# The attention stage's ten steady turns: five passes of a loop, or straight code

### What does this kernel compute?

```python
def _L0_attn_ref(x, Wq, bq, Wk, bk, Wv, bv, Wo, bo):
    b, s, d = x.shape
    h, hd = (NUM_HEADS, HEAD_DIM)
    ...
    q = split_heads(x @ Wq + bq)
    k = split_heads(x @ Wk + bk)
    v = split_heads(x @ Wv + bv)
    scores = jnp.einsum('bhqd,bhkd->bhqk', q, k) / math.sqrt(hd)
    ...
    scores = jnp.where(causal[None, None], scores, jnp.asarray(-10000.0, scores.dtype))
    probs = jax.nn.softmax(scores, axis=-1)
    ctx = jnp.einsum('bhqk,bhkd->bhqd', probs, v)
    ctx = ctx.transpose(0, 2, 1, 3).reshape(b, s, d)
    return ctx @ Wo + bo
...
    probs = jax.nn.softmax(logits.astype(jnp.float32), axis=-1)
    top_w, top_idx = jax.lax.top_k(probs, TOP_K)
    top_w = top_w / jnp.sum(top_w, axis=-1, keepdims=True)
    ...
    h = jax.nn.silu(jnp.einsum('td,edf->tef', x, w1)) * jnp.einsum('td,edf->tef', x, w3)
    out_e = jnp.einsum('tef,efd->ted', h, w2)
    out = jnp.einsum('ted,te->td', out_e, combine)
...
x = _layernorm(x + _L0_attn_ref(x, ...), axis=-1)
x = _layernorm(x + _L0_ffn_ref(x, ...), axis=-1)
```

### What does the change do?

The turns from -1 to 17 are all written out, with a constant counter and without the loop. Each engine's program in the attention stage becomes longer by eight turns.

```diff
 def turns(eng, B, body):
 
-    first = 3
-    pairs = (B - 3 - first) // 2
-    for c in range(-1, first):
-        body(Turn(0, c, B))
-    with eng.Fori(0, pairs) as j:
-        for c in (first, first + 1):
-            body(Turn(j, c, B, steady=True))
-    for c in range(first + 2 * pairs, B + 2):
+    for c in range(-1, B + 2):
         body(Turn(0, c, B))
```

### Where does the old version spend its time?

The page is one execution under the profiler, slowest core; times in us unless marked ns, Lnnn a source line. Parts: engine busy times, 40 slices in busy tenths (PEclk is TensorE's granted clock), DMA queues, the critical chain, the costliest instruction groups (busy, mean ns, idle before and its releaser), DMA issues. The chain is left out here.

```text
span 1280.3 us, 33729 instructions
## 1 busy us (share of the span) xinstructions
PE 1021.3 (80%) x10838; PEld 719.1 (56%) x10961; DVE 793.6 (62%) x2071; ACT 701.0 (55%) x1452; POOL 517.1 (40%) x532
## 2 busy tenths in 40 slices
PE   2878888887888878866878946999999998789800
PEld 0435445454554544543445535899999997678700
DVE  5778788787887878889768145333333334665434
ACT  1267677675776667764656543555555554444400
POOL 0134344333343343433888670740000007775075
PEclk9989999898999999998979657999999999999955
DMA  3822233123322232222232341321111113333122
GB/s 118 325 76 79 82 97 94 48 74 93 102 59 62 89 98 76 69 69 73 81 109 87 132 130 30 96 79 46 47 47 45 47 48 94 97 109 93 50 66 66
DMA packets 100282, 108.31 MB, mean 85 GB/s; under 512 B 16976, under 2 KB 79440, under 8 KB 100176
## 3 DMA queue, kind: packets, MB, share of 16 engines
q1 hardware_dynamic: 91024, 89.20, 23.1%
q0 software_dynamic: 8192, 16.79, 4.4%
q10 hardware_dynamic: 960, 0.79, 0.2%
HBM read 57.96 MB, written 43.78 MB: 79 GB/s over the span
## 5 line engine op out<-in xcount | busy, mean ns | idle before, releaser
L585 POOL TENSOR_SCALAR_AFFINE_SELECT probs<-probs 128x1024 f32<-128x1024 f32 x128 | 140.0, 1094 | 315.7 <-ACT probs L804 315.6
L804 ACT ACTIVATE probs<-t_bank 128x512 f32<-128x512 f32 x256 | 153.0, 598 | 194.8 <-PE t_bank L662 154.9
L910 DVE TENSOR_REDUCE row_max<-s_bank 128x4 f32<-128x512 f32 x256 | 176.1, 688 | 108.6 <-PE s_bank L667 106.1
L1257 POOL DMA_INDIRECT picks<-y_slots,slot x128 | 123.3, 963 | 280.9 <-DMA y_slots<-y_out 204.7
L662 PE MATMUL t_bank<-arena 51*128 51x128 bf16 (+2 forms) x1792 | 221.3, 252 | 4.8 <-ACT probs L804 2.1
L723 PE MATMUL c_bank<-probs,v_aug 128*32 128x128 f32 (+2 forms) x3584 | 191.5, 341 | 0.1
L1402 PEld LDWEIGHTS y_bank<-arena,h_t 128*128 128x128 f32 x1136 | 150.1, 194 | 18.4 <-issue 7.0
L1402 PE MATMUL y_bank<-arena,h_t 128*128 x1136 | 152.9, 278 | 2.7 <-ACT h_t L1357 1.5
L807 ACT ACTIVATE probs<-t_bank 128x512 f32<-128x512 f32 x256 | 152.8, 597 | 0.0
L667 PE MATMUL s_bank<-arena 48*128 48x128 bf16 x1024 | 106.6, 228 | 56.6 <-DVE row_max L910 34.8
L244 POOL DMA_INDIRECT x_slots<-x,slot x128 | 125.6, 981 | 63.5 <-issue 34.3
(11 more groups left out here) (156 smaller groups left out, 1785.6 us busy)
## 6 DMA issues: line engine op xcount, KB each, us to landing
parts<-part SPq DMA_DIRECT2D x96, 128.0 KB, 2.4
arena<-parts SPq DMA_DIRECT2D x128, 96.0 KB
x_in<-x_slots SPq DMA_DIRECT2D x142, 64.0 KB
y_slots<-y_out SPq DMA_DIRECT2D x142, 64.0 KB
arena<-parts SPq DMA_DIRECT2D x128, 64.0 KB
x_slots<-probs SPq DMA_DIRECT2D x16, 512.0 KB, 5.5
x_t<-in_x_t SPq DMA_DIRECT2D x16, 256.0 KB, 2.9
arena<-parts SPq DMA_DIRECT2D x128, 32.0 KB
```

Of the source, the lines that this page charges most:

```text
L585: pool.affine_select(out=blocks, in_=blocks, compare_op=ALU.is_ge, fill=0.0, base=0, pattern=[[0, PAIR * NT], [1, P]], channel_multiplier= ...
L804: act.activation(diagonal, t_bank[0][:], ACT.Exp, scale=SCALE).then_inc(t_taken[0], 1)
L910: nc.vector.tensor_reduce(row_max[:, half, :, at], s_bank[0][:].rearrange("p (n c) -> p n c", n=NT), AX.X, ALU.max).then_inc(s_taken[0], 1)
```

### What were the times without the change?

| | us |
|---|---|
| time, median of 3 runs | 1274.46 (1273.94 to 1277.86) |
| the profiled execution's own time | 1281.99 |
| its span | 1280.3 |
| TensorE matmul busy | 1021.3 (80%) |
| VectorE busy | 793.6 (62%) |
| ScalarE busy | 701.0 (55%) |
| GpSimd busy | 517.1 (40%) |

### What did the forecast say?

TensorE was taken to feed everything, ScalarE and VectorE waiting for its score banks. Four back jumps at 4.8 us each, 19.1 us, came off 1274.46 us to give 1255.4 us, range 1250.5 to 1262 us.

### What happened to the run time?

Change in run time: -1.5%.

| | before | after |
|---|---|---|
| median, us (4 runs each) | 1276.16 (1273.94 to 1279.03) | 1256.95 (1256.53 to 1258.11) |
| the profiled execution's own time, us | 1281.99 | 1256.53 |
| its span, us | 1280.3 | 1254.5 |
| TensorE matmul busy, us | 1021.3 (80%) | 1037.7 (83%) |

The ratio is 0.9848, with a 95% interval of 0.9827 to 0.9868: faster by 19.2 us. The two spans differ by 25.8 us, largely because the profiled execution of before lies 5.8 us above its median.

The account below looks back on a forecast made before the run.

Parts of the forecast that it names:

- the jumps are what the loop costs, 19.1 us: Attention loop: eight turns at 38.97 us are 311.76 of 330.86 us; four back jumps cost 19.1 us, which the change removes.
- the expert stage behind it: The expert stage needs the attention stage's results, so nothing of the 19.1 us gain was expected to be given back.
- the wait is for instructions: At the loop's back jumps: only said that straight code's instructions are fetched instead of being read again; no size given.
- a jump costs more than the stall because the other engines drain and refill: At each back jump: 4.8 us, a little more than TensorE's stall of up to 4.4 us, as other engines drain and refill.
- the sum: Whole kernel: 1274.46 us less 19.1 us for four back jumps gives 1255.4 us.
- straight code could be slower: Eight written-out turns at 41.81 us would need 334.5 us, kernel 1278.1 us; chance of slower by over 0.3%: 0.03.

### Why was the prediction right?

It forecast 1255.4 us, and 1256.95 us was measured, 19.2 us less than before. The main cause of that: TensorE's jump back to the top of the loop, four times, at 4.2 to 4.8 us an instruction, because the code at its target was fetched only then: two packets of 16 KB of instructions were brought during each. With TensorE alone put back into the loop, and everything else written out, the kernel took 1275.4 us; the four turns behind its jumps were 19.3 us longer than the others.

**That the jumps are what the loop costs, 19.1 us.** Right, and sized right. The way to it, the length of a turn over a jump less that of a turn inside a pass, counted the whole price without knowing what it was made of. In the two traces the four jump turns make 19.1 us of the 20.9 us that eight turns became shorter. Next to nothing of it was given back, as the prediction said of the expert stage behind it: GpSimd's last layer-norm step came 26.0 us earlier (736.68 for 762.67 us), and the span ended 25.8 us earlier.

**That the wait is for instructions.** The prediction said only that the loop's instructions are read again. The runs show it: with TensorE's loop cut into five loops of one pass, with their counters and comparisons, the kernel took 1257.9 us; with four taken back jumps over next to nothing 1258.4 us; with four forward jumps over 1,200 matmuls that are never run, and no loop's register work, 1273.5 us, at 3.3 to 3.8 us a branch. So neither the counter nor the taken jump costs it; what lies between the jump and its target does. The traces show the fetch itself: during every jump of over 2.9 us, 16 in four kernels, one or two packets of 16 KB of instructions are brought, and the branch ends 1.3 to 1.8 us after the last of them. What fills these last 1.3 to 1.8 us is open. A taken branch took 3.3 to 4.8 us over a pass or 1,200 matmuls (without the announcement), and 0.2 us to a target with next to nothing in between; the loop's program brought 12 more packets of 16 KB than the straight one (81 for 69). How much code TensorE holds, and so from what distance a jump has to wait, no run shows. Not taken, its compare-and-branch took 67 to 83 ns, and 205 to 227 ns taken to such a near target.

**That a jump costs more than the stall because the other engines drain and refill.** This step was wrong in its reason. The pause itself costs less than the stall: where nothing jumps, TensorE waits 1.32 us at that place anyway, for VectorE. What is lost on top of the pause goes with the clock that follows. With the jump's target announced ahead, two jumps stopped TensorE for 2.57 and 2.62 us; behind one the granted clock fell to 0.50 for six microseconds and the turn was 4.1 us longer than a turn without a jump, behind the other it stayed at 1.00 and the turn was 1.4 us longer. So 2.7 us of that jump were the clock. The 1.4 us of the other are the pause less the usual wait (2.62 less 1.32 us) and leave 0.1 us for a refill. In the kernel before, TensorE stood 15.8 us at its four jumps, 10.5 us more than four waits of 1.32 us; by this estimate the other 8.6 us of the 19.1 us go with the clock. It fell to 0.50 behind all four; behind the jump that ended ahead of the matmul at 313.98 us (columns: from and to, length, busy us and instructions of PE, PEld, DVE, ACT and POOL, granted clock, DMA share, GB/s):

```profile
314.00:316.00 2.00, 2.00 (x16) 1.10 (x17) 0.85 (x2) 0.81 (x2) 0.00 (x0) 0.50 0.03 8
316.00:318.00 2.00, 1.76 (x2) 0.34 (x2) 0.51 (x2) 0.39 (x2) 0.00 (x0) 0.50 0.00 0
```

That the clock falls behind some pauses and not behind others may also be why the loop's times spread over 11 us (1271.8 to 1282.7 in 23 runs) and the straight kernel's over 1.6 us in 4. The mean granted clocks of these 23 runs point that way: 0.931 in the shortest, 0.915 to 0.920 in the five longest, of 1280.9 us and more. Jump by jump it was not measured.

**What the sum left out.** The turns inside a pass became 0.27 us shorter each, 1.8 us in all over the eight turns. It isn't TensorE's register work: with TensorE alone looped they took 38.70 to 38.72 us, with the other four engines looped 38.98 to 39.01 us. Which of the four it is was not settled. Another 4.9 us of the two spans lie ahead of and behind those turns. These 6.7 us the sum missed, and the two spans differ by 25.8 us and not by 19.1. That the sum still met the 19.2 us between the medians is partly luck: its rows are from an execution 5.8 us above the median of before, and the two errors nearly cancel.

**That only TensorE's loop matters,** as I expected before TensorE's turns alone were written out, is not so. With TensorE alone written out the kernel took 1267.5 us, 10.5 us more than with all of them. At the third of VectorE's jumps its first reduction of a pass started 0.45 us late, and TensorE waited 1.86 us for it instead of 1.32 us; behind the three others its clock fell. While TensorE stood at its own jump, most of this was hidden: with TensorE looped the other four engines' loops cost 3.6 us (1278.95 less 1275.38 us).

**That straight code could be slower,** the prediction's way to the other side, at 41.8 us a turn, didn't happen: the eight turns took 38.7 us each, but for one of 39.05 us. The late turns that had suggested it took 41.35 us here; they were straight code before and after, and carry scatters and routing, which the eight turns don't. That these are what makes them longer was not tested.

### What carries over to other kernels?

Measure a loop by the work's own period: the time between two steps that come once a turn, over a jump and inside a pass; it holds the stall and what follows it. An idle time before the first instruction of a pass that nothing in the profile explains, here up to 4.40 us, can be a jump to code that has to be fetched; the duration of the branch itself (4.2 to 4.8 us here) and the instruction packets during it (two) tell. Here the engine with some 2,000 instructions in a pass was the one to write out first, and the others with it, since their own loops came to light when it stopped standing. A pause of TensorE is to be priced with the granted clock of the microseconds behind it: two of 2.6 us were worth 4.1 us at 0.50 and 1.4 us at 1.00.

### What did the hardware show that I had not expected?

- The same branch instruction took 0.07 us not taken, 0.2 us to a near target, 3.3 to 3.8 us over 1,200 matmuls and 4.0 to 4.8 us back over a pass. Each long branch ended 1.3 to 1.8 us after the last 16 KB packet of instructions that was brought during it. Announcing the target at the top of the pass left one packet of two and brought 2.9 to 3.6 us, not 0.2 us. Why not more is open.
- Two pauses of TensorE of nearly the same length, 2.57 and 2.62 us, were followed by a clock of 0.50 and of 1.00, and so were worth 4.1 and 1.4 us.
- A pause of 0.45 us where VectorE's loop goes back, 0.06 us of it the branch, lengthened that turn by 0.7 us (39.71 us for 38.98 us) where TensorE's clock held, and the other three by 2.0 to 2.2 us.
